# Interleaving the contraction rows of stacked queries and keys: every sixth partition instead of sixteen neighbours

## The chip, the cores and the metric

The kernel is one program on one core of a Trainium2 chip. The metric is the device time of the whole program in microseconds (us), the median of the runs shown. Engines are called as the profile calls them: PE is TensorE (PEld its weight loads), DVE is VectorE, ACT is ScalarE, POOL is GpSimd, SP is SyncE. SPq and ACTq are the queues of SP and ACT, on which they issue DMAs.

## The reference, cut to what matters

A transformer layer on x of shape (4, 512, 512), fp32: attention with 32 query heads over 8 key heads of size 16, rotary embedding, causal mask; residual and layer norm; a gated feed-forward part of width 1792 with weights built as mean + coefficient * sign(difference); residual and layer norm.

```python
q, k = rope(x @ Wq.T), rope(x @ Wk.T)            # 32 and 8 heads of 16
logits = einsum('bhqd,bhkd->bhqk', q, repeat(k, 4)) / sqrt(16)
attn = softmax(where(causal, logits, lowest))
x = layernorm(x + einsum('bhqk,bhkd->bhqd', attn, v) @ Wo.T)
W1, W2, W3 = (mean + mean(|w - mean|) * sign(w - mean) for each weight)
x = layernorm(x + (silu(x @ W1.T) * (x @ W3.T)) @ W2.T)
```

## The kernel before, in words

The attention part runs in sections, one per batch element (b = 0 to 3) and one to drain. A section has eight steps `st`, one per key head; a step has eleven units `n`, each some 128 query rows of some of the four query heads of that key head. In one step PE works on three heads at different stages: `pass1` makes scores from which DVE takes row maxima (`maxima`, line 955), `pass2`, two steps later, makes transposed scores with the maximum subtracted, from which ACT makes exponentials (line 710), and `pv` multiplies these with V (line 1265). Between the units PE projects the next tiles of queries and keys (`project`, the matmuls of lines 1126 to 1128) and the attention output.

The scores are made in bfloat16 with fp32 accuracy. Each fp32 value of a query or key is split in three bfloat16 parts, high, middle and low, and the six products of parts that matter are summed in the contraction: a head of size 16 becomes 6 * 16 = 96 contraction rows (`ROWS`). `Qs` holds these 96 rows for the 32 query heads, `Ks` for the 8 key heads, 512 bfloat16 values per row and head. `Q_PARTS = (0, 0, 1, 1, 0, 2)` and `K_PARTS = (0, 1, 0, 1, 2, 0)` say which part goes into copy n of the six. Rows 96 to 98 of `Qs` take the split maxima (`mT`, line 477) and are ones in `Ks`; `pass2` contracts over 99 rows, `pass1` over 96. All copies of one head's sixteen dimensions must be in `Qs` and in `Ks` on the same rows; a sum over rows does not depend on which rows they are.

A projected tile of 8 query heads arrives as 128 partitions (dimension * 8 + head). DVE multiplies by cosine and sine (`rope_products`), POOL adds, ACT and POOL make the three parts in `parts` (for the second of the first three tiles in `masked`): `high` and `middle` are ACT lines 698 and 702, `low` is POOL line 567. As soon as a part is there, SP copies it into the stack, once per copy n: `stack_q` (line 413), one DMA of 128 KB from 128 partitions into 16 partitions of `Qs` with 8 heads each, 96 times in all. Three of these are issued by ACT instead (line 805). Keys of b = 0 go the same way into `Ks` (line 434, six DMAs); those of b = 1 to 3 go by a tensor in DRAM, `k_dram` (line 418), and from there in halves of 4 heads, 64 KB a DMA (`stack_k`, line 425, 36 DMAs). A part's buffer is free for the next tile when its stack DMAs have landed (`part_free`).

SP issues in the order that its program has, and waits in that order: within a step come the gather of attention outputs (`Oc`, line 460), the inverse denominators (line 445), the maxima (line 477), the stacks of part 0, two loads of x (`xraw`, line 406), then `Inv` (line 451), denominators and outputs of the head three steps back (lines 501 and 503, the tensor `Oe`), and the stacks of parts 1 and 2. ACT's queue issues weight loads of 512 KB (`y<-wall`, line 728) during attention for the feed-forward coefficients. The two queues share the core's 16 DMA engines.

Before section 0 PE projects three tiles (`FIRST`: the keys and two query tiles of b = 0), DVE, ACT and POOL split them (`first_tiles`, ACT's loop from line 795), and PE waits at the start of section 0 for `q_in[0]` and `k_in[0]`, the landings of six `Qs` and six `Ks` stack DMAs. The feed-forward part follows the last section and is bound by PE.

Of the kernel before, what the change touches and what calls it, by code (L numbers as in the profile page):

```python
# [36 lines left out]
NH, NKV, HD = 32, 8, 16  # L37
# [9 lines left out]
ROWS = 6 * HD  # L47
Q_PARTS = (0, 0, 1, 1, 0, 2)
K_PARTS = (0, 1, 0, 1, 2, 0)
# [128 lines left out]
def hold(eng, semaphore, value, passed):  # L178


    eng.wait_ge(semaphore, value)
    if not isinstance(value, int):
        eng.sem_inc(passed, 1)


def layer(nc, xt, x, wqkv, wo, wall, cos, sin, ident, identf, mask, out):
    with ExitStack() as top:
        def sem(name):
            return top.enter_context(nc.semaphore(name))
# [25 lines left out]
        k_in = [sem(f"k_in{i}") for i in range(2)]  # L215
# [82 lines left out]
        k_dram = nc.dram_tensor("k_dram", (3, HD, NKV, S), BF16, kind="Internal").ap()  # L298
        with ExitStack() as ctx:
# [17 lines left out]
            with ExitStack() as first:  # L317


                def sb1(name, shape, dt):  # L320
                    return first.enter_context(nc.sbuf_tensor(name, shape, dt))
# [8 lines left out]
                parts = sb1("parts", [P, 3, S], BF16)  # L330
                Qs, Ks = sb1("Qs", [P, NH, S], BF16), sb1("Ks", [P, NKV, S], BF16)
# [30 lines left out]
            def first_parts(n):  # L362
                return masked if n == 1 else parts
# [3 lines left out]
            def first_rope(n):  # L367
                return xraw if n == 1 else rp
# [20 lines left out]
            with nc.Block() as block:  # L389

                @block.sync
                def _(sp):
# [15 lines left out]
                    def stack_q(i, r, part, done):  # L408
                        hold(sp, done, r + 1, passed)
                        for n in range(6):  # L410
                            if Q_PARTS[n] == part:
                                src = first_parts(r) if isinstance(r, int) and r < len(FIRST) else parts
                                sp.dma_start(Qs[HD * n:HD * (n + 1), 8 * i:8 * i + 8, :],
                                             src[:, part, :]).then_inc(q_in[i][part], 16)

                    def keep_k(r, part, done):
                        hold(sp, done, r + 1, passed)
                        sp.dma_start(k_dram[part], parts[:, part, :]).then_inc(k_kept[part], 16)

                    def stack_k(b, half):  # L420
                        for part in range(3):
                            hold(sp, k_kept[part], b * 16, passed)
                        h = slice(4 * half, 4 * half + 4)
                        for n in range(6):
                            sp.dma_start(Ks[HD * n:HD * (n + 1), h, :], k_dram[K_PARTS[n], :, h, :]).then_inc(k_in[half], 16)

                    def stacks(tile, b, r, part):
                        done = (hi_out, mid_out, lo_out)[part]
                        if tile == K_TILE and isinstance(r, int) and r == 0:

                            sp.wait_ge(done, 1)
                            for n in range(6):
                                if K_PARTS[n] == part:
                                    sp.dma_start(Ks[HD * n:HD * (n + 1), :, :], parts[:, part, :]).then_inc(k_in[0], 16)
                        elif tile == K_TILE:
                            keep_k(r, part, done)
                            if part == 2:
                                stack_k(b, 0)
                        else:
                            stack_q(tile, r, part, done)  # L440
# [21 lines left out]
                    def section(sec):  # L462
                        b = sec.b
                        for st in range(NKV):
# [3 lines left out]
                            if st == 2 and sec.cur and sec.prev:  # L468
                                hold(sp, p2_done, b * NKV * NU, passed)
                                stack_k(b, 1)  # L470
# [18 lines left out]
                            if mine:  # L489
                                stacks(tile, b + (who == "nxt"), r + b * N_ROPE, 0)  # L490
# [14 lines left out]
                            if mine:  # L505
                                stacks(tile, b + (who == "nxt"), r + b * N_ROPE, 1)
                            if mine:
                                stacks(tile, b + (who == "nxt"), r + b * N_ROPE, 2)
# [145 lines left out]
                def _(act):  # L654
# [41 lines left out]
                    def high(r, to=parts, ro=rp):  # L696
                        act.wait_ge(added, r + 1)
                        act.activation(to[:, 0], ro[:, 0], ACT.Copy).then_inc(hi_out, 1)

                    def middle(r, to=parts, ro=rp):  # L700
                        act.wait_ge(rest, r + 1)
                        act.activation(to[:, 1], ro[:, 1], ACT.Copy).then_inc(mid_out, 1)
# [92 lines left out]
                    for n, (tile, r) in enumerate(FIRST):  # L795
                        if n == 2:
                            act.wait_ge(k_in[0], 96)
                        high(r, first_parts(n), first_rope(n))
                        middle(r, first_parts(n), first_rope(n))
                        if n == 1:  # L800
                            for part, done in ((1, mid_out), (2, lo_out)):
                                act.wait_ge(done, n + 1)
                                for m in range(6):
                                    if Q_PARTS[m] == part:
                                        act.dma_start(Qs[HD * m:HD * (m + 1), 0:8, :], first_parts(n)[:, part, :]
                                                      ).then_inc(q_in[0][part], 16)
                    sections(Run(act, section))
                    pair(0, True, False)
# [593 lines left out]
```

## Time and profile before

| | us |
|---|---|
| median of 3 runs | 947.07 |
| lowest, highest | 946.88, 948.54 |
| the profiled execution | 951.91 |
| its span, first to last instruction | 950.1 |
| PE busy in it | 877.4 (92%) |
| DVE busy in it | 707.3 (74%) |
| ACT busy in it | 339.5 (36%) |
| POOL busy in it | 276.4 (29%) |

The span is 1.8 us shorter than the profiled execution's time, which is 4.8 us above the median. Attention takes the span up to about 470 us, the feed-forward part the rest. Busy shares are means over both; the waits, the chain that ended last and the windows say where an engine waits and for what. "PEclk" is the granted clock of PE as a share of its full 2.4 GHz; "DMA share" is the mean busy share of the 16 DMA engines in a window. It can pass 1, as each packet's time counts in the window in which the packet began, and packets of an engine overlap a little.

### The profile page before, as it was taken

The page shows a single profiled execution, that of the slowest core. Times are in us where ns is not written, and L with a number is a line of the kernel's source. Part 1 is how long each engine was busy: PE and PEld are TensorE (multiplying, and loading weights), DVE is VectorE, ACT ScalarE, POOL GpSimd, SP SyncE. Part 2 cuts the span into 40 slices and gives each one's busy share as a digit, 9 for nine tenths or more (in the row PEclk, how much of TensorE's full clock was granted, in tenths as well). Part 3 has the DMA queues.
Part 4 walks back from the last instruction along what each step waited for, and adds up shares of the span by engine and source line. Part 5 has one row for each costly group of instructions (what it writes and reads, how often), then busy time and mean ns, then how long its engine had stood idle before and what let it go on. Part 6 is the DMA issues. An engine that isn't in the chain of part 4 may idle for free.

```text
span 950.1 us, 15560 instructions
## 1 busy us (share of the span) xinstructions
PE 877.4 (92%) x5186; PEld 617.6 (65%) x5186; DVE 707.3 (74%) x1875; ACT 339.5 (36%) x669; POOL 276.4 (29%) x338
## 2 busy tenths in 40 slices
PE   4489979899989999998999999999999999999993
PEld 3245545455545555554777888888888888888882
DVE  8587848777676688767668877787787778777776
ACT  3147747656574565656411111111111111111114
POOL 2355635745375443322141011101101110110012
PEclk9689989999998999998999999999999999999997
DMA  7947875865895765611221101101110111010004
GB/s 209 140 123 181 189 193 160 173 159 151 198 191 131 167 149 143 156 49 48 71 120 67 51 17 67 66 7 59 66 66 0 66 66 55 11 66 1 0 1 177
DMA packets 49691, 95.27 MB, mean 100 GB/s; under 512 B 11424, under 2 KB 25760, under 8 KB 48608
## 3 DMA queue, kind: packets, MB, share of 16 engines
q1 hardware_dynamic: 42720, 68.96, 27.3%
q10 hardware_dynamic: 6912, 25.56, 10.3%
q8 instruction: 32, 0.52, 0.2%
q14 instruction: 27, 0.22, 0.1%
HBM read 66.45 MB, written 14.02 MB: 85 GB/s over the span
## 4 chain that ended last, share of the span: by engine, by line
PE 73%; DVE 13%; DMA 6%; issue 2%; ACT 2%; SPq 1%; POOL 1%; ACTq 0%; DVEq 0%; POOLq 0%
PE PS L1126 19%; PE PS L1127 18%; PE PS L1128 18%; PE PS L1237 6%; PE PS L1265 5%; DVE masked L955 5%; PE PS L1254 5%; PE PS L1256 2%; DMA Qs<-mT 2%; DMA o_dram<-Oe 1%; DMA Qs<-parts 1%; DMA Qs<-masked 1%; DVE rp L947 1%; DVE y L853 1%; ACT y L668 1%
## 5 line engine op out<-in xcount | busy, mean ns | idle before, releaser
L955 DVE CUSTOM_DVE_ANT_0 masked<-PS,mkw 128x384 bf16<-128x384 f32 (+3 forms) x512 | 225.9, 484 | 90.6 <-PE PS L1237 89.6
L710 ACT ACTIVATE Pt<-PS 128x512 f32<-128x512 f32 (+1 forms) x352 | 188.0, 560 | 149.4 <-PE PS L1256 148.4
L1126 PE MATMUL PS<-XH,WH 128*128 128x512 f32 x448 | 175.0, 391 | 1.6 <-DVE XL L914 1.5
L1128 PE MATMUL PS<-XH,WL 128*128 128x512 f32 x448 | 174.4, 389 | 0.0
L1127 PE MATMUL PS<-XL,WH 128*128 128x512 f32 x448 | 174.3, 389 | 0.0
L1237 PE MATMUL PS<-Ks,Qs 96*128 96x384 bf16 (+3 forms) x512 | 133.1, 314 | 36.8 <-DVE negM L955 21.5
L662 ACT ACTIVATE sg<-PS 128x512 f32<-128x512 f32 x56 | 33.6, 600 | 366.3 <-PE PS L1128 366.3
L1254 PE MATMUL PS<-Qs,Ks 99*128 99x256 bf16 (+3 forms) x512 | 140.3, 308 | 7.1 <-DMA Qs<-mT 7.0
L543 POOL TENSOR_TENSOR Wr<-Wr 128x512 f32<-128x512 f32 x42 | 54.1, 1316 | 307.2 <-DMA Wr<-wall 307.2
L853 DVE TENSOR_TENSOR y<-PS,y 128x512 f32<-128x512 f32 x224 | 139.3, 680 | 0.0
L1237 PEld LDWEIGHTS PS<-Ks,Qs 96*128 96x128 bf16 x512 | 41.4, 100 | 109.2 <-DVE negM L955 61.5
L1256 PE MATMUL PS<-idb,mkw 128*128 128x128 bf16 x512 | 101.1, 223 | 0.0
L1126 PEld LDWEIGHTS PS<-XH,WH 128*128 128x128 f32 x448 | 84.1, 188 | 20.0 <-DVE XL L914 2.5
L1128 PEld LDWEIGHTS PS<-XH,WL 128*128 128x128 f32 x448 | 84.1, 188 | 17.4
L1127 PEld LDWEIGHTS PS<-XL,WH 128*128 128x128 f32 x448 | 84.1, 188 | 17.1
L1126 PE MATMUL PS<-WH,hH 128*128 128x512 f32 x224 | 87.6, 391 | 0.4 <-DVE y L976 0.2
L1128 PE MATMUL PS<-WH,hL 128*128 128x512 f32 x224 | 87.2, 389 | 0.0
L1127 PE MATMUL PS<-WL,hH 128*128 128x512 f32 x224 | 87.2, 389 | 0.0
L842 DVE TENSOR_TENSOR hf<-PS,hb 128x512 f32<-128x512 f32 x53 | 36.6, 691 | 66.2 <-PE PS L1128 66.1
L1265 PE MATMUL PS<-Pt,V 128*32 128x512 f32 (+3 forms) x1024 | 84.0, 448 | 0.0
L1256 PEld LDWEIGHTS PS<-idb,mkw 128*128 128x128 bf16 x512 | 51.4, 100 | 24.3 <-issue 2.4
L1254 PEld LDWEIGHTS PS<-Qs,Ks 99*128 99x128 bf16 x512 | 51.2, 100 | 12.9 <-issue 9.6
(115 smaller groups left out, 1235.7 us busy)
## 6 DMA issues: line engine op xcount, KB each, us to landing
y<-wall ACTq DMA_DIRECT2D x42, 512.0 KB, 5.4
Wr<-wall SPq DMA_DIRECT2D x42, 512.0 KB, 4.7
Qs<-parts SPq DMA_DIRECT2D x90, 128.0 KB, 5.1
o_dram<-Oe SPq DMA_DIRECT2D x32, 256.0 KB, 3.5
Oc<-o_dram SPq DMA_DIRECT2D x16, 256.0 KB
Inv<-inv_dram SPq DMA_DIRECT2D x16, 256.0 KB
xraw<-xt SPq DMA_DIRECT2D x14, 256.0 KB, 5.4
y<-x ACTq DMA_DIRECT2D x3, 1024.0 KB, 5.6
```

The costliest lines, as they stand in the source:

```text
L543: pool.tensor_tensor(w[:, 0], w[:, 0], w[:, 1], ALU.subtract).then_inc(w_diff, 1)
L710: act.activation(Pt[t][:, h:h + m, :], PS[:, BANKS_P2[(g[0] * NU + n) % 3], 0:m * w].rearrange("p (m w) -> p m w", m=m), ACT.Exp, scale=SC ...
L842: a = flink(dve.tensor_tensor(hf[:], PS[:, 2 * par + 1, :], hb[:], ALU.mult))
L853: dve.tensor_tensor(yt, PS[:, BANK_Y + t, :], yt, ALU.add).then_inc(y_free, 1)
L955: least = dve.tensor_tensor_reduce(masked[:, (g[0] * NU + n) % 2, i * w:(i + 1) * w], bank, mkw[:, S - w:S], -1.0, -MASKED, ALU.add, ALU.m ...
L1126: pe.matmul(dst, stH, moH, start=(k == 0), stop=False)
L1127: pe.matmul(dst, stH, moL, start=False, stop=False)
L1128: return pe.matmul(dst, stL, moH, start=False, stop=(k == n - 1))
L1237: last = pe.matmul(bank[:, i * w:(i + 1) * w], Qs[0:ROWS, GH * g[1] + h0 + i, P * t:P * (t + 1)], Ks[0:ROWS, g[1], 0:w], start=True, stop= ...
L1254: pe.matmul(bank[:, i * w:(i + 1) * w], Ks[0:ROWS + 3, g[1], P * t:P * (t + 1)], Qs[0:ROWS + 3, GH * g[1] + h0 + i, P * t:S], start=True, ...
L1256: last = pe.matmul(bank[:, i * w:i * w + P], mk, idb[:], start=False, stop=True)
L1265: last = pe.matmul(PS[32 * h:32 * (h + 1), BANK_O, P * t:S], V[:, t, g[1], :], Pt[t][:, h, :], start=(t == 0), stop=(t == QT - 1), tile_po ...
```

## The change

The stack's rows are numbered otherwise. Before, copy n of the six took rows 16 n to 16 n + 15, dimension d on row 16 n + d. Now dimension d of copy n is on row 6 d + n, in `Qs` and `Ks` alike. So each stack DMA writes 16 partitions that lie six apart (n, n + 6, ..., n + 90) instead of 16 neighbours. Number, size, source, queue and order of the DMAs stay, and so do the matmuls over rows 0 to 95 or 98. Each engine's instructions are the same in number and order; only the destinations of 138 DMAs differ: lines 413 (93), 805 (3), 434 (6) and 425 (36).

```diff
                     def stack_q(i, r, part, done):
...
-                                sp.dma_start(Qs[HD * n:HD * (n + 1), 8 * i:8 * i + 8, :],
+                                sp.dma_start(Qs[n:ROWS:6, 8 * i:8 * i + 8, :],
                                              src[:, part, :]).then_inc(q_in[i][part], 16)
...
                     def stack_k(b, half):
...
-                            sp.dma_start(Ks[HD * n:HD * (n + 1), h, :], k_dram[K_PARTS[n], :, h, :]).then_inc(k_in[half], 16)
+                            sp.dma_start(Ks[n:ROWS:6, h, :], k_dram[K_PARTS[n], :, h, :]).then_inc(k_in[half], 16)
...
                     def stacks(tile, b, r, part):
...
-                                    sp.dma_start(Ks[HD * n:HD * (n + 1), :, :], parts[:, part, :]).then_inc(k_in[0], 16)
+                                    sp.dma_start(Ks[n:ROWS:6, :, :], parts[:, part, :]).then_inc(k_in[0], 16)
...
-                                        act.dma_start(Qs[HD * m:HD * (m + 1), 0:8, :], first_parts(n)[:, part, :]
+                                        act.dma_start(Qs[m:ROWS:6, 0:8, :], first_parts(n)[:, part, :]
                                                       ).then_inc(q_in[0][part], 16)
```

## Rows read from the trace of the kernel before

**Rows 1.** The page: span, PE's busy time, the chain that ended last by engine.
```profile
span 950.1 us, 15560 instructions
...
PE 877.4 (92%) x5186; PEld 617.6 (65%) x5186; DVE 707.3 (74%) x1875; ACT 339.5 (36%) x669; POOL 276.4 (29%) x338
...
PE 73%; DVE 13%; DMA 6%; issue 2%; ACT 2%; SPq 1%; POOL 1%; ACTq 0%; DVEq 0%; POOLq 0%
```

**Rows 2.** Waits of PE: who waited for whom, us in total, times, longest.
```profile
PE PS L1237 <- DVE negM L955: 21.5, 38, 1.7
PE PS L1237 <- DMA Qs<-masked: 14.1, 1, 14.1
...
PE PS L1254 <- DMA Qs<-mT: 7.0, 2, 5.4
```

**Rows 3.** Timeline 16 to 37 us: start, length, engine, line, operation, idle before.
```profile
18.01 3.92 SPq L434 DMA_DIRECT2D Ks<-parts  x6
22.23 1.84 SPq L413 DMA_DIRECT2D Qs<-masked  x3
...
23.62 2.02 ACTq L805 DMA_DIRECT2D Qs<-masked  x3
...
25.07 0.69 DVE L1004 TENSOR_TENSOR rp<-rp 128x512 f32<-128x512 f32 x1
27.16 0.63 ACT L698 ACTIVATE parts<-rp 128x512 bf16<-128x512 f32 x1 [3.56 <-DMA Ks<-parts]
...
29.20 0.69 DVE L1014 TENSOR_TENSOR parts<-rp,parts 128x512 bf16<-128x512 f32 x1 [0.69 <-ACT parts L702]
...
33.81 1.01 PE L1237 MATMUL PS<-Ks,Qs 96*128 96x128 bf16 x6 [14.14 <-DMA Qs<-masked]
34.44 0.29 DVE L955 CUSTOM_DVE_ANT_0 masked<-PS,mkw 128x128 bf16<-128x128 f32 x1 [4.54 <-PE PS L1237]
```

**Rows 4.** Windows: busy time of each engine, PEclk, DMA share, GB/s.
```profile
20.00:32.00 12.00, 0.00 (x0) 0.00 (x0) 6.88 (x11) 4.59 (x8) 2.23 (x2) 0.68 1.13 124
...
216.80:217.40 0.60, 0.60 (x5) 0.21 (x4) 0.26 (x3) 0.60 (x3) 0.60 (x1) 1.00 0.79 266
```

**Rows 5.** DMAs issued in 18:34, 59:62, 210:219: count, KB, us from issue to landing.
```profile
Qs<-masked ACTq DMA_DIRECT2D x3, 128.0 KB, 8.2
...
Qs<-parts SPq DMA_DIRECT2D x3, 128.0 KB, 3.8
...
k_dram<-parts SPq DMA_DIRECT2D x3, 128.0 KB, 1.9
```

**Rows 6.** The chain that ended last, 98 to 130 us: start, length, what.
```profile
98.94 9.39 DMA Qs<-parts
...
110.32 5.06 DMA k_dram<-parts
...
120.20 7.19 DMA Qs<-mT
```

**Rows 7.** Windows of 2 us behind the wait that ended at 127.5 us.
```profile
128.00:130.00 2.00, 2.00 (x18) 0.90 (x20) 0.78 (x4) 1.19 (x2) 0.41 (x2) 0.50 1.08 167
...
132.00:134.00 2.00, 2.00 (x9) 1.14 (x7) 0.63 (x3) 0.92 (x2) 1.28 (x1) 0.60 0.61 136
```

**Rows 8.** Two windows of section 1.
```profile
166.00:168.00 2.00, 1.07 (x16) 0.44 (x8) 1.93 (x11) 0.41 (x2) 2.00 (x3) 1.00 1.23 137
...
246.00:248.00 2.00, 0.87 (x8) 0.49 (x8) 0.69 (x7) 0.40 (x1) 0.73 (x4) 1.00 0.90 311
```

**Rows 9.** Section 2: chain, timeline of DVE, and windows, 278 to 294 us.
```profile
278.63 5.88 DMA xraw<-xt
...
284.54 0.43 DVE L935 CAST xH<-xraw 128x512 fp32r<-128x512 f32 x1 [1.71 <-DMA xraw<-xt]
...
286.00:288.00 2.00, 1.28 (x8) 0.72 (x6) 2.00 (x6) 0.60 (x1) 1.64 (x2) 0.80 1.01 279
...
292.00:294.00 2.00, 2.00 (x8) 1.22 (x8) 1.13 (x3) 0.99 (x3) 0.97 (x1) 0.50 0.27 54
```

## The prediction

> **What bounds the kernel now.** I read the page first. PE is busy 92% of the span, and 73% of the chain that ended last is PE; DMAs hold 6% of it [rows 1]. So only time in which PE waits, or runs at its lower clock because it waited, can be won. The second view is the list of PE's waits [rows 2]. Three matter: 14.1 us once for `Qs<-masked`, 7.0 us in two pieces for `Qs<-mT` (5.4 and so 1.6), and 21.5 us in 38 small pieces for DVE's maxima. The first two are landings of DMAs. The third view is the chain and the timeline around these waits, and windows of 2 us for the clock. All of it lies before 470 us. In the feed-forward part no stack DMA is left, PE is the bound, and a start that is earlier by so much ends earlier by so much.
>
> **How fast a stack DMA goes now.** From 20 to 32 us nothing is in flight but stack DMAs. The 16 engines show a busy share of 1.13, yet move 124 GB/s [rows 4]. A stack DMA of 131,072 B thus takes 131,072 / 124,000 = 1.06 us. The nearest other transfer is `k_dram<-parts`: the same 128 source partitions, the same 1 KB pieces, the same size, but DRAM as target. It shows 266 GB/s at a share of 0.79 [rows 4], that is 0.49 us. So neither the source nor the size of the pieces sets the 124 GB/s; what is left is the write side, sixteen neighbouring partitions. SP issues six in 3.92 us [rows 3], 0.65 us each. At 1.06 us each, arrivals beat departures and a backlog grows; below 0.65 us there would be none.
>
> The Trainium skill (SBUF — State Buffer, section "Door 1: The DMA port swizzle") has 16 DMA ports, each shared by groups of four neighbouring partitions, and about 27 GB/s for a port: sixteen neighbours reach four ports, some 109 GB/s. The 124 GB/s measured is near that. By the same page's table, rows n, n + 6, ..., n + 90 reach at least thirteen ports with at most two rows on one; 16 KB at 27 GB/s gives 0.60 us, an estimate from that page. No run here shows it yet.
>
> From rows alone the new transfer time has these bounds: 0.49 us, the DRAM write, from below, and 1.06 us, nothing changed, from above. I take 0.55 us, near the DRAM write, since the source side and the piece size are those of that transfer. Then SP's 0.65 us sets the pace and no backlog forms.
>
> **The parts of the change.** No instruction is added, removed or moved, and the matmuls read as many rows as before, so every engine's own work costs nothing more. Issuing may cost otherwise; I take it as unchanged (the rival below prices it). The 36 `Ks<-k_dram` DMAs are 64 KB each and go the same way; they count inside the second item.
>
> *1. The start.* The last of the six `Qs` stacks of tile 0 is issued by ACT from 24.99 us on (the third of three that begin at 23.62 and take 2.02 us together), and lands just before 33.81, some 8.6 us later; ACT's three take 8.2 in the median [rows 3, 5]. Before it are six `Ks` and three `Qs` stacks from SP. PE starts section 0 at 33.81 us. Without a backlog the landing is about that of `k_dram<-parts`, 1.9 us [rows 5], plus 0.25 us for the longer issue (0.65 against 0.4) and a little for the write, up to the 3.8 us of three `Qs` DMAs that begin with few ahead of them [rows 5]. I take 2.9: landing at 27.9, so PE could start 5.9 us earlier. Does something else come late? DVE must finish `first_tiles` before the first maxima. Its last step ends at 29.89 now, since ACT's `high` waited 3.56 us for `Ks<-parts` and began at 27.16 [rows 3]. With the keys landed by 25, it waits for the sum at 25.07 to 25.76 instead, and everything behind it moves by 27.16 - 25.8 = 1.4 us: DVE is free at 28.5. The first maxima now begin at 34.44; then PE at 27.9 plus the 0.6 us of the first matmuls gives 28.5 as well. Both agree on **5.9 us**. Bounds: 4.9 if the landing takes 3.8, and 5.9, as DVE's 28.5 is late next.
>
> *2. Section 0, the wait of 5.4 us up to 127.5.* The chain is: a trio of `Qs<-parts` lands after 9.39 us; that frees the buffer for the next tile's middle part; POOL's low part follows; `k_dram<-parts` lands after 5.06; SP, which waited for it, issues six `Ks<-k_dram`, then `Oc`, and only at 120.20 the maxima, which land after 7.19 us [rows 6]. In the 9.39 us two trios are in flight between other loads; four of their DMAs, each 0.5 us shorter, make the trio land 2.0 us earlier. The six key DMAs write the same sixteen neighbours; at 124 GB/s 64 KB takes 0.53 us, at twice the rate 0.26, and the queue ahead of the maxima loses another 6 * 0.27 = 1.6 us at most; part of that lies beside SP's own issuing, 0.42 to 0.46 each, so I count 0.9. The part of the maxima's landing in which a stack trio runs beside it gives 0.5. Sum 3.4 us of 5.4. What is late next is a weight load of 512 KB on ACT's queue, which is in flight at the same time and which the change does not touch.
>
> Behind the wait PE runs at 0.50 of its clock, 1.2 GHz, until about 133.2 (0.60 as the mean of 132 to 134) [rows 7]: 6 us at half speed, 3.0 us lost. In section 1 PE was idle 1.13 us of 246 to 248, and 0.93 us of 166 to 168, with the clock at 1.00 in both [rows 8]; behind a wait of some 2 us it may hold. I count half, 1.5. Together **4.9 us**, bounds 2.0 (the trio alone) and 8.4 (all of it).
>
> *3. Section 1, the piece of 1.6 us at 246* [rows 2, 8], again the maxima behind stacks and loads: **1.2 us**, bounds 0 and 1.6. The idle time at 166 to 168 stands beside a DVE that is busy 1.93 of 2 us: DVE binds there, and I count nothing, at most 0.9.
>
> *4. Section 2.* At 278.63 SP issues a load of x behind three stacks; it lands after 5.88 us, DVE waits 1.71 us for it, and PE in turn for DVE's maxima. Then PE's clock is at 0.50 from 287 to 294 [rows 9], 7 us, 3.5 us lost. The three stacks ahead of the load are worth 3 * 0.5 = 1.5 us, so the wait nearly goes: 1.5 us, and a third of the clock's loss, 1.2: **2.7 us**, bounds 0 and 5.2.
>
> Sum: 5.9 + 4.9 + 1.2 + 2.7 = 14.7 us, against the profiled execution 951.91 - 14.7 = 937.2. The median lies 4.8 us under that execution, at its 947.07 the same gain gives **932.4 us**. If all upper bounds hold, 5.9 + 8.4 + 1.6 + 0.9 + 5.2 = 22.0 gives 925; with some of DVE's small waits gone too, 923. The lower bounds give 4.9 + 2.0 = 6.9, so 940.
>
> **The rivals.**
>
> *Nothing changes: 947 us.* The 124 GB/s could belong to SBUF-to-SBUF copies as such, or to the fact that each engine writes all its 8 KB into a single partition, which stays. Against it speaks only that no other transfer shows the same limit; for it, that no row shows a copy of this size from SBUF to SBUF with another spread. Then PE still starts at 33.8.
>
> *Only the start: 941 us.* The rate doubles, but the later waits belong to the 512 KB and 256 KB loads that run beside the stacks; what the stacks give back, the loads take. For it: in those stretches the engines also move these loads, up to 311 GB/s [rows 8]. Gain 5.9 us. The Trainium skill (the same page, section "The DMA setup-cost knee") gives every transfer about 2 us that do not scale with bytes; by that rule alone the 1.06 us would be the small part of each landing, and a lone stack DMA would land only 0.5 us sooner, 2 us over the four places and so about 945. The 1.9 us of `k_dram<-parts` [rows 5] agrees with the rule; the 8.6 us landing at the start is queueing, which it leaves to the rate.
>
> *Slower: 959 us.* The DMA of a destination with a step may be split over fewer engines. An engine moves about 266 / 16 / 0.79 = 21 GB/s [rows 4]. The point of decision is 124 / 21 = 5.9: on eight engines a stack would take 0.78 us and still win, on four 1.56 us, 0.5 more than now. Then the start grows by 12 * 0.5 = 6 us and the sections' waits by some 2 us each, 12 in all, with the clock no better. For it: nothing in the profile. Against: source and destination keep 128 and 16 rows. The Trainium skill (DMA: Bandwidth & Descriptors, section "Why a DMA increments its semaphore by 16 and not by 1") takes the largest number up to 16 that divides both, which stays 16; no run here shows it for a step.
>
> **How the numbers follow.** Forecast 0.65; only the start, or less, 0.12; nothing 0.14; slower 0.09. A measurement of this kernel can tell about 0.2%, 2 us, from no change. So faster 0.77, same 0.14, slower 0.09. The predicted time is that of the forecast, 932.4. The range goes from 923, all bounds together, over 941 and 945 to 947.5, which takes in half of the case in which nothing changes; left out are the slower case, the other half and a tail of 0.04 below.
>
> **What would show it.** Right: the windows from 20 to 27 us show over 180 GB/s while stacks alone are in flight, the ACT queue's `Qs<-masked` land in about 3 us instead of 8.2, PE's wait for them is near 8 instead of 14.1 us, and PE begins section 0 near 28. The wait for the maxima at 127 is under 3 us, and PE's clock behind it, and at 287 to 294, stays nearer 1.00. Wrong: still 124 GB/s at a busy share above 1 (the spread is not the limit); stacks that land fast while the waits in the sections keep their length (loads, not stacks); a longer issue per stack DMA than 0.65 us on SP (then the backlog moves from the engines to SP's queue, and what stands behind it there, `Inv`, `Oe` and the maxima, gets later).

## The result and the profile after

| | before | after |
|---|---|---|
| median of 6 runs, us | 947.46 | 940.11 |
| lowest, highest | 944.04, 948.87 | 938.28, 942.75 |
| ratio, 95% interval | | 0.9924 [0.9907, 0.9941] |
| the profiled execution | 951.91 | 940.09 |

The changed kernel is 7.35 us faster in the median; forecast was 14.7. The two profiled executions lie 11.8 us apart, more than the medians, and part of the explanation below is about that.

The page of the changed kernel: span, PE, and the chain by engine. They answer to [rows 1].

```profile
span 938.3 us, 15560 instructions
...
PE 877.5 (94%) x5186; PEld 618.0 (66%) x5186; DVE 705.2 (75%) x1875; ACT 340.0 (36%) x669; POOL 276.2 (29%) x338
...
PE 78%; DVE 14%; issue 2%; ACT 2%; DMA 1%; POOL 1%; SPq 1%; ACTq 0%; DVEq 0%; POOLq 0%
```

PE has the same work, 877.5 us; the DMAs' share of the chain went from 6% to 1%. PE's waits after (answering to [rows 2]):

```profile
PE PS L1237 <- DVE negM L955: 18.6, 36, 1.1
PE PS L1237 <- DMA Qs<-masked: 8.1, 1, 8.1
...
PE PS L1254 <- DMA Qs<-mT: 4.5, 1, 4.5
```

The start behaves as the working said. Windows of the stretch in which stacks alone are in flight (columns as in [rows 4]), DMAs issued from 18 to 34 us (as [rows 5]), and the timeline at the start of section 0 (as [rows 3]):

```profile
20.00:26.00 6.00, 0.35 (x2) 0.00 (x0) 5.74 (x10) 1.33 (x3) 0.00 (x0) 0.75 0.72 195
```

```profile
Ks<-parts SPq DMA_DIRECT2D x6, 128.0 KB, 2.4
...
Qs<-masked SPq DMA_DIRECT2D x3, 128.0 KB, 2.5
Qs<-masked ACTq DMA_DIRECT2D x3, 128.0 KB, 2.8
```

```profile
18.70 3.93 SPq L434 DMA_DIRECT2D Ks<-parts  x6
...
28.49 1.01 PE L1237 MATMUL PS<-Ks,Qs 96*128 96x128 bf16 x6 [8.14 <-DMA Qs<-masked]
...
29.21 0.28 DVE L955 CUSTOM_DVE_ANT_0 masked<-PS,mkw 128x128 bf16<-128x128 f32 x1
```

195 GB/s at a DMA share of 0.72 is SP's issue pace, no longer the engines' limit (124 at 1.13 before). ACT's three stacks land in 2.8 us instead of 8.2. DVE's first maxima begin at 29.21 instead of 34.44, 5.2 us earlier, though this execution was already 0.69 us late when the first key part was issued (18.70 against 18.01). The median landing of 2.8 us is near the estimate of 2.9, which came from rows.

The wait in section 0 hardly moved: 4.5 us, against 5.4 before. The chain after, around it (answering to [rows 6]), and SP's key DMAs there:

```profile
105.11 5.07 DMA k_dram<-parts
...
115.69 5.82 DMA Qs<-mT
```

```profile
110.26 4.12 SPq L425 DMA_DIRECT2D Ks<-k_dram  x6
114.48 0.67 SPq L460 DMA_DIRECT2D Oc<-o_dram  x1
115.19 0.45 SPq L445 DMA_DIRECT2D inv_dram<-inv  x1
115.69 0.82 SPq L477 DMA_DIRECT2D Qs<-mT  x1
```

The trio's landing of 9.39 us has left the chain, which gained 0.3 us by it, as the last section works out. The landing of the key part in DRAM takes 5.07 us as before (5.06). The six key DMAs take SP 4.12 us where they took 2.65: over all 36 the median issue went from 420 to 589 ns. The first line is that of before, the second that of after (minimum, median, maximum in ns):

```profile
L425 SPq DMA_DIRECT2D Ks<-k_dram x36: 317/420/1161, 115.5 to 367.1; - x36
```

```profile
L425 SPq DMA_DIRECT2D Ks<-k_dram x36: 561/589/1212, 110.3 to 358.3; - x36
```

In the sections too the stacks land sooner: the median from issue to landing over all 90 of them, before and after.

```profile
Qs<-parts SPq DMA_DIRECT2D x90, 128.0 KB, 5.1
```

```profile
Qs<-parts SPq DMA_DIRECT2D x90, 128.0 KB, 2.9
```

And PE's clock falls in new places. Windows after:

```profile
122.00:124.00 2.00, 2.00 (x18) 0.90 (x19) 0.78 (x4) 1.19 (x2) 0.48 (x3) 0.50 0.96 287
...
164.00:166.00 2.00, 2.00 (x10) 1.05 (x9) 1.38 (x7) 1.75 (x5) 1.79 (x2) 0.50 0.34 85
224.00:226.00 2.00, 2.00 (x18) 1.34 (x20) 1.70 (x6) 1.73 (x5) 2.00 (x3) 0.59 0.43 108
...
270.00:272.00 2.00, 2.00 (x9) 1.07 (x8) 1.49 (x6) 2.00 (x5) 1.28 (x3) 0.50 0.55 145
330.00:332.00 2.00, 2.00 (x15) 1.11 (x17) 1.25 (x4) 1.84 (x6) 2.00 (x3) 0.54 0.56 145
```

Before, such stretches behind the start stood at 54, 127, 287, 434 and 448 us, the first three 6 to 7 us long; after, this profile has seven, the first 6 to 7 us long and the others 3 to 4. The second profiles, which come below, have five each. The mean granted clock over the span is 0.971 before and 0.972 after, and 0.974 in both second profiles.

### The profile page after: what moved, and what is told of

It reads as the page before. It is cut to its first block, busy times and chain, and to the rows that moved or that the text cites. A ratio compares the mean times of both kernels' runs of the same rounds, so it can differ in the third digit from the quotient of the medians.

```text
span 938.3 us, 15560 instructions
## 1 busy us (share of the span) xinstructions
PE 877.5 (94%) x5186; PEld 618.0 (66%) x5186; DVE 705.2 (75%) x1875; ACT 340.0 (36%) x669; POOL 276.2 (29%) x338
## 4 chain that ended last, share of the span: by engine, by line
PE 78%; DVE 14%; issue 2%; ACT 2%; DMA 1%; POOL 1%; SPq 1%; ACTq 0%; DVEq 0%; POOLq 0%
PE PS L1126 19%; PE PS L1128 19%; PE PS L1127 19%; PE PS L1237 7%; PE PS L1265 6%; DVE masked L955 5%; PE PS L1254 5%; PE PS L1256 2%; DVE rp L947 1%; DVE y L853 1%; ACT y L668 1%; DVE bnst L981 1%; DMA Qs<-mT 1%; DVE y L976 1%; DVE xH L935 1%
## 5 line engine op out<-in xcount | busy, mean ns | idle before, releaser
L1265 PE MATMUL PS<-Pt,V 128*32 128x512 f32 (+3 forms) x1024 | 86.2, 456 | 0.0
```

The source lines that it names most:

```text
L1265: last = pe.matmul(PS[32 * h:32 * (h + 1), BANK_O, P * t:S], V[:, t, g[1], :], Pt[t][:, h, :], start=(t == 0), stop=(t == QT - 1), tile_po ...
```

## The experiments

A ruler for all of them: DVE copies the split maxima (`COPY mT`) once per step, 32 times. The times of the 7th, 11th, 23rd and 32nd copy cut the attention part into the start with six steps of section 0, the end of section 0 with the long wait, the middle, and the end. Each row is one profiled execution.

| kernel | 7th | 11th | 23rd | 32nd | span | 7th to 11th |
|---|---|---|---|---|---|---|
| before | 117.35 | 169.88 | 339.27 | 441.41 | 950.1 | 52.53 |
| before, second profile | 117.37 | 166.93 | 334.60 | 435.31 | 943.6 | 49.56 |
| after | 112.40 | 162.78 | 328.05 | 430.28 | 938.3 | 50.38 |
| after, second profile | 111.77 | 164.37 | 327.74 | 429.92 | 938.7 | 52.60 |
| start only | 111.20 | 160.30 | 325.97 | 428.16 | 936.3 | 49.10 |
| sections only | 116.28 | 168.09 | 332.80 | 435.05 | 942.4 | 51.81 |
| small loads | 110.66 | 154.89 | 319.61 | 423.37 | 930.5 | 44.23 |
| keys in one DMA | 111.75 | 156.01 | 323.90 | 426.15 | 934.5 | 44.26 |
| PE busy, 35 matmuls | 109.65 | 161.34 | 324.81 | 428.44 | 935.4 | 51.69 |
| all together | 109.43 | 154.48 | 317.73 | 421.36 | 928.8 | 45.05 |

From the 32nd copy to the end of the span it is 507 to 509 us in every row: what is won in attention is kept. From the 7th copy to the 32nd it took 324.1 and 317.9 us before and 317.9 and 318.2 after: beside its second profile, the kernel before loses nothing against the changed one behind the start.

**The kernel before, again.** No edit.

> The kernel before, unchanged, for a second profile. The profiled execution before lay 4.8 us above its median, and the two profiles differ by 11.8 us where the medians differ by 7.35. Theory A (the profiled execution before was an unlucky one): this profile is 3 to 5 us shorter, and one of the waits of 120 to 128 us or 278 to 294 us, or the lower clock behind it, is missing or shorter. Rival (the profiled execution after is lucky): this profile is again near 951, with the same waits. In both, PE's wait for the stacks at the start stays at 14 us, as it is queueing and not chance.

Median 948.00 against 948.66 beside it, ratio 1.0001 [0.9982, 1.0019]. The profiled execution took 945.45 us, 6.5 less than the first. PE's wait for the maxima in section 0 was 3.6 us, not 5.4, and the piece of 1.6 us in section 1 was not there at all; the start was the same to 0.02 us at the 7th copy.

```profile
PE PS L1237 <- DVE negM L955: 20.9, 38, 1.6
PE PS L1237 <- DMA Qs<-masked: 14.2, 1, 14.2
...
PE PS L1254 <- DMA Qs<-mT: 3.6, 1, 3.6
```

So the execution on which the prediction's sum rests had longer waits in the sections than another of the same kernel. Theory A holds in its direction; 6.5 us is more than its 3 to 5. The wait for the maxima differs by 1.8 us between two executions of one kernel, the stretch from the 7th to the 11th copy by 3.0 us, the wait at the start by 0.1.

**Rows interleaved in pairs.** Copies 0 and 1 share rows 0 to 31, 2 and 3 rows 32 to 63, 4 and 5 rows 64 to 95.

```diff
-                                sp.dma_start(Qs[n:ROWS:6, 8 * i:8 * i + 8, :],
+                                sp.dma_start(Qs[32 * (n // 2) + n % 2:32 * (n // 2) + n % 2 + 31:2, 8 * i:8 * i + 8, :],
```

(and so at the three other places)

> The stack's rows interleaved in pairs of copies only: a stack DMA writes every second partition over a reach of 31, n = 0, 1 in rows 0 to 31, n = 2, 3 in rows 32 to 63, n = 4, 5 in rows 64 to 95. Theory (a group of four neighbouring partitions shares a write path): half as many engines share a path as before, so a stack DMA takes about 0.55 to 0.6 us, below SP's 0.65 us per issue; PE's wait at the start is 8.1 to 8.7 us, and the time is that of the step of six, 939 to 941. Rival (what counts is how far the rows reach over the 128 partitions): about 32 of 128 reached, the rate improves little, PE's wait at the start is over 11 us and the time 943 or more.

Median 939.54, ratio 0.9922 [0.9899, 0.9945], PE's wait at the start 8.2 us. A reach of 32 partitions does as well as one of 96. The rival fell, and the theory gave the numbers; the next run narrows it.

**Stack DMAs alone, by step.**

```diff
+            for i in mine:
+                eng.dma_start(dst[0:16, i], src[:]).then_inc(landed[0], 16)
+            eng.wait_ge(landed[0], 16 * N)
+            for i in mine:
+                eng.dma_start(dst[16 * (i % 6):16 * (i % 6) + 16, i], src[:]).then_inc(landed[1], 16)
...
+                eng.dma_start(dst[0:31:2, i], src[:]).then_inc(landed[2], 16)
...
+                eng.dma_start(dst[0:61:4, i], src[:]).then_inc(landed[3], 16)
...
+                eng.dma_start(dst[i % 6:96:6, i], src[:]).then_inc(landed[4], 16)
...
+                eng.dma_start(dst[0:121:8, i], src[:]).then_inc(landed[5], 16)
...
+                eng.dma_start(d_dram[i], src[:]).then_inc(landed[6], 16)
```

> All of the layer's work is left out; the kernel only issues stack-like DMAs (128 partitions x 1 KB into 16 partitions x 8 KB, bfloat16), twelve at a time, six by SP and six by ACT, in seven batches, each after the one before has landed, and then copies x to the output. Batches: rows 0 to 15; sixteen neighbours at 16 * (i mod 6), as before; step 2; step 4; step 6 with start i mod 6, as after; step 8; and into DRAM. Theory (four neighbours share a path of about 30 GB/s): 1.1, 1.1, 0.55 to 0.65, 0.55 to 0.65, 0.5, 0.55 to 0.65 and 0.5 us per DMA. Rival (reach over the 128 partitions): 1.1, 1.1, 0.95, 0.7, 0.5, 0.5, 0.5, so that step 2 and step 4 lie apart.

One window in the steady part of each batch, in the order of the batches (busy DVE and POOL, PEclk, DMA share, GB/s):

```profile
6.00:16.00 10.00, 0.00 (x0) 0.00 (x0) 1.00 1.16 99
23.00:32.00 9.00, 0.00 (x0) 0.00 (x0) 1.00 1.15 121
37.50:42.00 4.50, 0.00 (x0) 0.00 (x0) 1.00 1.14 210
47.00:52.00 5.00, 0.00 (x0) 0.00 (x0) 1.00 1.14 188
56.50:60.50 4.00, 0.00 (x0) 0.00 (x0) 1.00 1.14 230
66.00:71.00 5.00, 0.00 (x0) 0.00 (x0) 1.00 1.15 189
74.00:77.00 3.00, 0.00 (x0) 0.00 (x0) 1.00 1.03 339
```

Per DMA of 131,072 B: 1.32, 1.08, 0.62, 0.70, 0.57, 0.69 and 0.39 us. The engines are busy throughout, so this is the limit of the target. Steps 2, 4 and 8 reach 31, 61 and 121 partitions and give 210, 188 and 189 GB/s: the reach does not matter. Nor does a shared group of four neighbours tell all, as a step of 2 puts two rows in a group, steps of 4 and 8 put one, and these are no faster. The Trainium skill's map (SBUF — State Buffer, "Door 1: The DMA port swizzle") gives four ports for rows 0 to 15, eight for each of these three steps, at least thirteen for a step of six; by its table, for transfers of 1 MiB, four and eight ports give 104 and 189 to 196 GB/s. The runs agree, with 99 and 188 to 210, and 230 for the step of six. The value of 0.55 us taken for a step of six was 0.57; its lower bound, the DRAM write, is 0.39 here.

**The start alone, the sections alone.** Before, with the new rows in one half of the DMAs only (the first line for the one, the second for the other, and lines 434 and 805, or 425, with them).

```diff
+                                rows = slice(n, ROWS, 6) if isinstance(r, int) and r < len(FIRST) else slice(HD * n, HD * (n + 1))
```

```diff
+                                rows = slice(HD * n, HD * (n + 1)) if isinstance(r, int) and r < len(FIRST) else slice(n, ROWS, 6)
```

> Before, with the step of six only in the DMAs ahead of section 0: the six key DMAs and the twelve query DMAs of the first three tiles. All later stack DMAs write sixteen neighbours as before, so keys and queries do not match by rows and the scores are of mixed rows; the work is the same. Theory (most of the measured gain of 7.4 us is the start; the section waits give little in the median): PE's wait at the start is 8 us, the time is 5 to 6 us under before, 0.9935 to 0.9950 of it. Rival (start and sections share the gain as the prediction had it, 5.9 to 8.8, at half the size): 3 to 4 us under before.

> Before, with the step of six only in the DMAs of the sections (lines 413 from the fourth tile on, and 425); those ahead of section 0 write sixteen neighbours as before, so the scores are of mixed rows; the work is the same. The complement of the run with the start alone. Theory (the sections give nothing in the median: what stands behind their waits is the loads of ACT's queue, and the key DMAs cost SP 0.17 us more each): time within 1.5 us of before, ratio 0.998 to 1.002, PE's wait at the start 14 us. Rival (the sections' stacks are worth a part of the 7.4 us): 2 to 4 us under before.

Start alone: 941.61, ratio 0.9928 [0.9913, 0.9942], 6.8 us. Sections alone: 945.15, ratio 0.9977 [0.9956, 0.9999], 2.2 us, with an interval from 0.1 to 4.2. PE's wait at the start was 8.1 us in the first and 14.2 in the second, its wait for the maxima in section 0 3.1 and 5.3. The first expectation's upper end (6 us) was passed by a little, the second missed its 1.5 us by 0.7. The whole change has 0.9924, and 0.9938 [0.9916, 0.9959] in its repetition: nearly all of the gain is the start.

**Small loads of weights.**

```diff
-                        act.dma_start(co[:, c % 2], wall[b, c]).then_inc(co_in[c % 2], 16)
+                        m = P if b == 0 and c < 2 else 16
+                        act.dma_start(co[0:m, c % 2], wall[b, c, 0:m]).then_inc(co_in[c % 2], 16)
```

> After, with the weight loads that ACT issues during attention cut to 16 of 128 partitions from the third load on, 64 KB instead of 512 KB (the coefficients come out otherwise). Theory (PE's wait of 4.5 us for the maxima in section 0 is the weight loads': they hold the key part's landing in DRAM at 5.1 us and the maxima's at 5.8): the key part lands in about 2 us, the maxima in 2 to 3, PE's wait falls to 0 or 1 us, and the lower clock behind it goes. The time is 3 to 8 us under after. Rival (SP's order alone makes the wait): the wait stays above 3 us.

Median 935.76, ratio 0.9867 [0.9853, 0.9881], some 5.4 to 6.7 us under after by the ratios. PE's wait in section 0 is gone, and the clock stays up:

```profile
110.00:130.00 20.00, 20.00 (x176) 10.95 (x175) 14.74 (x68) 14.26 (x31) 11.41 (x16) 1.00 0.62 192
```

The two key parts issued together land in 2.2 us in the median instead of 3.6. With the same stack DMAs, 7th to 11th copy took 44.23 instead of 50.38 us: the wait needs the loads.

**The maxima first, the keys late.** Two moves in SP's order on the changed kernel, each in a run of its own.

```diff
-                            if part == 2:
-                                stack_k(b, 0)
...
                                 sp.dma_start(Qs[ROWS:ROWS + 3, h:h + GH, :], mT[:]).then_inc(max_in, 16)
+                            if sec.nxt and st == 7:
+                                stack_k(b + 1, 0)
```

> After, with one thing moved in SP's order: the six key stack DMAs of the first half, and SP's wait for the three landings in DRAM ahead of them, come one place later, behind the maxima of the next step instead of ahead of the gather. Theory (the 4.5 us that PE still waits for the maxima of section 0 are SP's own queue, which stands still for the landing of the key part in DRAM and then issues six key DMAs ahead of the maxima): that wait falls under 1 us, the lower clock behind it goes, and the median is 3 to 6 us under after, 934 to 937. Rival (the maxima land late because of the 512 KB loads on ACT's queue): the wait stays at 3 us or more, and the median is within 1.5 us of after.

Median 942.49, ratio 0.9937 [0.9914, 0.996]: not better than after. The wait for the maxima is gone as expected, but PE now waits three times at a section's start for keys, 6.5 us in all:

```profile
PE PS L1237 <- DMA Qs<-masked: 8.0, 1, 8.0
...
PE PS L1237 <- DMA Ks<-k_dram: 6.5, 3, 3.1
```

```diff
-                            gather(sec.tile(st, 4))
-                            keep_inverse(sec.tile(st, 4))
+                            early = st == 7
+                            if not early:
+                                gather(sec.tile(st, 4))
+                                keep_inverse(sec.tile(st, 4))
...
+                            if early:
+                                gather(sec.tile(st, 4))
+                                keep_inverse(sec.tile(st, 4))
```

> After, with one thing moved in SP's order: in the last step of a section the maxima go ahead of the gather of outputs and of the inverse denominators; the key stack DMAs stay where they are. Theory (the maxima are ready at 112.6 and issued at 115.7, so SP's queue holds them 3.1 us, of which gather and denominators are 1.2): the maxima land 1 to 2 us earlier, PE's wait falls from 4.5 to about 3 us, and nothing else gets late; the time is 0.5 to 2 us under after. Rival (the landing is set by loads in flight, not by the issue): wait and time unchanged within 0.5 us.

Median 943.73, ratio 0.9951 [0.9938, 0.9963], no faster than after and perhaps slower (0.9924 and 0.9938, with intervals that touch this one); neither theory had that. The maxima came early and PE did not wait for them; a few us later it waited for ACT, and ACT for a landing of outputs, 7.4 us, in flight with ACT's own loads (waits from 115 to 132 us):

```profile
POOL Oc L583 <- DMA Inv<-inv_dram: 8.9, 1, 8.9
ACT Oe L724 <- DMA o_dram<-Oe: 7.4, 1, 7.4
PEld PS L1259 <- ACT Pt L715: 5.9, 1, 5.9
PE PS L1259 <- ACT Pt L715: 5.6, 1, 5.6
```

**The keys in one DMA.** The copies are made on the way into DRAM.

```diff
-                        sp.dma_start(k_dram[part], parts[:, part, :]).then_inc(k_kept[part], 16)
+                        for n in range(6):
+                            if K_PARTS[n] == part:
+                                sp.dma_start(k_dram[:, n], parts[:, part, :]).then_inc(k_kept[part], 16)
...
-                        for n in range(6):
-                            sp.dma_start(Ks[n:ROWS:6, h, :], k_dram[K_PARTS[n], :, h, :]).then_inc(k_in[half], 16)
+                        sp.dma_start(Ks[0:ROWS, h, :], k_dram.rearrange("d n h s -> (d n) h s")[:, h, :]).then_inc(k_in[half], 16)
```

> After, with the keys of b = 1 to 3 going otherwise through DRAM: the six copies are made on the way into DRAM, in the order of the rows (six DMAs of 128 KB, three of them for part 0, two for part 1, one for part 2), and each half comes back in one DMA of 96 partitions x 4 KB instead of six of 16 partitions. Behind the last landing in DRAM SP then issues one key DMA instead of six (0.6 instead of 4.1 us), so the maxima of the next step are issued some 3 us earlier. Theory (SP's order holds the maxima of section 0 for 3.1 us, the loads in flight the rest): PE's wait falls from 4.5 to 1 to 2.5 us; the time is 0 to 3 us under after. Rival (what the earlier maxima give, the next landing behind ACT's loads takes back, as in the run with the maxima first): PE waits elsewhere in section 0 and the time is that of after or up to 3 us above.

Median 935.50, ratio 0.9857 [0.982, 0.9893]: 5 us under after in the medians, more than expected. SP issues the maxima at 111.98 instead of 115.69, and PE waits for no DMA in section 0:

```profile
109.67 0.34 SPq L426 DMA_DIRECT2D Ks<-k_dram  x1
110.11 0.67 SPq L461 DMA_DIRECT2D Oc<-o_dram  x1
110.83 0.44 SPq L446 DMA_DIRECT2D inv_dram<-inv  x1
111.98 0.81 SPq L478 DMA_DIRECT2D Qs<-mT  x1
```

7th to 11th copy: 44.26 us, as with small loads. So either cause can be taken away: the queue that stands ahead of the maxima on SP, or the loads that stretch it.

**The same, with the load of x moved** (`X_LOAD = (2, 6)` for `(0, 6)`).

> As the run before, and ACT's load of 1 MB of x for the residual (three of them) moves from the first step of a section to its third. Theory (the loads of ACT's queue in the first step hold the landings of outputs and maxima there): PE's waits on DMAs and on ACT in the first two steps of section 0 go to 1 us or less, and the time is 2 to 5 us under after. Rival (the 512 KB weight loads alone matter): no change against the run before within 1 us.

Median 933.41, 2.1 us under the run before, but ratio 0.9857 [0.9824, 0.989], the same as there; whether the move helps stays open.

**The changed kernel again.** No edit.

> The changed kernel once more, on the same chip as the three beside it, for a second profile. Expected 0.9907 to 0.9941 of before as measured; the landmarks of the sections (the copies of the maxima) lie within 2 us of those of the first profile, PE's wait at the start at 8.1 us, that in section 0 at 3 to 5 us.

Median 940.71, ratio 0.9938 [0.9916, 0.9959]. The landmarks lie within 1.6 us; the wait at the start is 8.1, that in section 0 5.5 us, above the 5 expected. Over the two profiles of each kernel that wait was 5.4 and 3.6 before, 4.5 and 5.5 after: the change did not shorten it.

**PE kept busy while it waits.** Matmuls into two PSUM banks that nobody reads, 20 and then 35 of them.

```diff
                         project(0, FIRST[2][0], (2, 0), k)
+                    for k in range(35):
+                        pe.matmul(PS[:, 2 + k % 2, :], wqH[:, 0, 0:P], xH[:, 0], start=True, stop=True)
```

> After, with 20 more matmuls of 128x512 on PE between the third projected tile and section 0, into two PSUM banks that nobody reads, so that PE is busy while it waits for the stacks. Theory (the idle wait of 8 us costs once more behind it, since PE then works at 0.50 of its clock until 37 us, and the prediction's sum left that loss in): PE's clock stays at 1.00 in 22 to 37 us, and the time is 1 to 3 us under after, not 4.4, as DVE binds part of that stretch. Rival (DVE binds all of it, so PE's clock there is worth nothing): the time is that of after within 0.5 us.

> As the run with 20 more matmuls, with 35: they took 0.234 us each, so 35 cover the 8.2 us of PE's wait at the start. Theory (the lower clock behind the start costs 1 to 3 us): PE's clock is 1.00 from 22 to 37 us, the maxima of step 3 (the landmark at 66.4 us) are copied 1 to 3 us earlier, the time is 1 to 3 us under after. Rival (DVE binds there): the landmark moves by less than 0.5 us and the time is that of after.

With 20 the ratio is 0.9904 [0.9888, 0.9919], and the landmarks are those of after to 0.1 us: the matmuls took 4.7 us, PE still sat idle for 3.5, and its clock fell to 0.50 at 30 us. That run tells nothing about the clock's worth. With 35, median 938.15, ratio 0.989 [0.9871, 0.9909]. The clock stays at 1.00, against 0.62 in the mean of the same stretch after; first the run with 35, then after:

```profile
20.00:38.00 18.00, 15.00 (x72) 9.84 (x70) 15.88 (x55) 4.61 (x8) 5.81 (x9) 1.00 0.81 216
```

```profile
20.00:38.00 18.00, 9.09 (x30) 4.84 (x28) 13.63 (x41) 4.66 (x9) 4.97 (x4) 0.62 0.80 219
```

The 7th copy comes 91.3 us behind the issue of the first key stack, in the two profiles of after 93.7 and 93.5, so 2.2 to 2.4 us sooner. The run with pairs, with the same wait and its clock back at 1.00 by 34 us instead of 36 to 37, has 92.3. The lower clock behind the start thus costs some 1 to 2.4 us. The median alone would not show it: the intervals of the runs with 20 and 35 overlap.

**All together.** Keys in one DMA, the load of x moved, 35 matmuls.

> The changed kernel with the keys copied on the way into DRAM and back in one DMA, the load of x moved to the third step, and the 35 matmuls at the start. If the gains add: 933.4 less what the clock at the start gives, 930 to 933. If the clock gives nothing: 933 to 935.

Median 931.17 against 949.47 beside it, ratio 0.9825 [0.9802, 0.9847]: within the 930 to 933 expected if the gains add. This beats both kernels.

## Why the prediction was right or wrong

*What a stack DMA is bound by: right.* The write side, by how close the sixteen target rows lie; 0.57 us where 0.55 was taken, and SP's issue then sets the pace. Shown by the batches by step and the run in pairs. That nothing but stacks is in flight from 20 to 32 us is not quite so, as ACT issues two weight loads at 28.55; but from 21 to 28 us, without them, the rate is 108 to 124 GB/s too.

*1. The start, 5.9 us: right.* The first maxima came 5.2 us earlier in an execution that was 0.69 us late before the stacks began, 5.9 together. By the 7th copy it is 5.0 to 6.2 in the profiles of after and of the start alone, and the start alone gives 6.8 us of the median with an interval from 5.5 to 8.3. PE's wait became 8.1, as said.

*2. Section 0, 4.9 us: this step failed, most of the miss.* All three terms of it went wrong. The trio was to land 2.0 us earlier and all behind it with it. It did land 2.2 us earlier; these are its lines before and after, the median from issue to landing last:

```profile
Qs<-parts SPq DMA_DIRECT2D x3, 128.0 KB, 9.3
```

```profile
Qs<-parts SPq DMA_DIRECT2D x3, 128.0 KB, 7.1
```

But the middle part that needs its buffer (ACT, line 702) is made by an engine that is at exponentials (line 710) just ahead of it. Before, then after:

```profile
107.71 0.50 ACT L710 ACTIVATE Pt<-PS 128x384 f32<-128x384 f32 x1
108.36 0.63 ACT L702 ACTIVATE parts<-rp 128x512 bf16<-128x512 f32 x1
```

```profile
102.77 0.50 ACT L710 ACTIVATE Pt<-PS 128x384 f32<-128x384 f32 x1
103.14 0.64 ACT L702 ACTIVATE parts<-rp 128x512 bf16<-128x512 f32 x1
```

It follows the exponential by 0.65 us before and by 0.37 after, so the trio held it for 0.3 us, and no more than that could be won; in the second profile of before the distance is 0.37 already. The prediction asked what was late next only for the end of the chain, the maxima, and not for this link of it.

The second term: the six key DMAs were to cost the queue 0.9 us less. Instead SP needed 1.5 us more to issue them here (4.12 after 2.65), and the maxima went out 5.43 us behind the first of them instead of 4.74 (5.92 instead of 4.90 in the second profiles). The third: the maxima's landing was to be 0.5 us shorter; the pieces of the chain are 7.19 and 5.82 us in the first profiles, 5.69 and 6.44 in the second, so no sign of it. And the landing of the key part in DRAM, 5.07 us after 5.06, was never the stacks': with small loads it takes 2.2 us in the median instead of 3.6. What bounds that wait is what was named as late next and as the rival: the loads of ACT's queue, together with SP's order. Taking either away ends the wait (0.6 us of it is back in the run with all together); the stack rate does not.

*The clock behind it, 1.5 us, and in section 2, 1.2 us.* That a wait of 2 us leaves the clock at 1.00 rested on two places [rows 8]. In after it fell behind two waits of 0.74 and 0.86 us at 160 us. The same two waits, 0.73 and 0.85, stand at 167 us in before and at 161 us in the second profile of after, and there the clock stayed at 1.00: whether a short wait costs the clock differs between executions. Windows of 2 us, added up behind the start, give 13.7 and 10.3 us lost to the lower clock before and 13.6 and 11.9 after, so nothing came back. The clock's loss at the start was left in the predicted time; it was worth 1 to 2.4 us.

*3 and 4. Sections 1 and 2, 3.9 us: the waits went, the time mostly did not.* The 1.6 us at 246 is absent from both profiles of after, but from the second of before as well, so the change is not shown to have taken it away. The wait of DVE for x in section 2 was read rightly: 1.71 and 1.64 us in the two profiles of before, 0.7 with the start alone, none in after and none in sections alone. The clock, which was to come back with it, fell elsewhere. From the 11th to the 23rd copy it took 169.4 and 167.7 us before and 165.3 and 163.4 after; but the start alone, whose sections write as before, has 165.7, and the sections alone have 164.7, so the two do not add. Up to the 32nd copy the gain is gone against the second profile of before (317.9 from the 7th, after 317.9 and 318.2). Where it is lost again stays open. Sections alone are worth 2.2 us, on the edge of what can be told from none, not 8.8.

*The execution.* The terms of items 2 to 4 were read from one execution, which took 3.0 us longer from the 7th to the 11th copy, and 1.7 us longer from there to the 23rd, than the second one of the same kernel.

So of the cases, "only the start: 941 us" is what happened; it stood at 0.12. Its reason, that the loads take what the sections' stacks give back, holds for the landings behind which PE waits, as the run with small loads shows. It does not hold for the trio, whose gain ended at ACT's own work. The case "slower" by a split over fewer engines did not occur: 230 GB/s in the batch with a step of six takes some eleven engines at the 21 GB/s of the prediction, far from four, and the mean busy share of all sixteen is 1.14 there. The stepped target does cost SP time, but only on the DMAs that come from DRAM; those from `parts` stay at 604 ns in the median.

## What to carry to other kernels

Into few partitions, a DMA should write rows that lie apart: every second one is enough. It pays where a queue of such DMAs stands ahead of something that an engine waits for. Trios in the middle of this kernel land 1.4 to 2.3 us sooner too, and the time got little or nothing from it. Before an earlier landing is counted, look at what the engine that needs it is doing until then. Before a wait deep in a kernel is priced, read it in two executions, since here one such wait was 5.4 us in one and 3.6 in the other, and look for what stands ahead of the awaited DMA on its issuing queue. An engine that must wait on a known stretch can be kept busy for all of it, since here only the full cover kept the clock.

## What was not expected of the hardware

- A DMA from DRAM whose target rows lie apart takes SP 589 ns to issue instead of 420, while one from 128 partitions takes 604 in both forms.
- In the windows, the first 200 KB or so of an empty queue into the same sixteen rows begin at 193 to 311 GB/s, and only then come the 99. They do not land at that rate: a trio issued alone lands after 3.8 us in the median into neighbours (at 59.3 us, before), after 2.4 with rows six apart (at 54.2 us, after).
- The same sixteen rows again and again take 99 GB/s, sixteen neighbours in turn 121.
- Two waits of PE of some 0.7 and 0.9 us in the same place of the program were followed by the clock at 0.50 in one execution, and at 1.00 in two others.
- PE's clock went to 0.50 by 30 us in the run with 20 matmuls, although PE had been at work again since 28.4 and idle for only 3.5 us before.
